# Norm sums by all-ones products on TensorE in a three-norm attention and feed-forward kernel

## What was changed

In the first norm TensorE sums 11 of the 16 blocks of x itself, by products with an all-ones 128 x 128 matrix in float32, which leave the sum on all partitions at once; GpSimd adds the other five, and one more pair of products adds those in. In the second and third norm GpSimd still adds all blocks and one pair of products replaces the sums and the spreading of the mean. The variance is taken before the sum over partitions: ScalarE squares the spread sums, VectorE subtracts them from acc_q, and eight small products give the sums by token. 1/std is multiplied into eight identity blocks side by side and spread by one pair of products. The centring reads the sum and scales it by -1/D in the same instruction. VectorE centres the first two blocks and splits a weight while it waits for the standard deviation. x comes in five pieces, the first two of two blocks, ahead of the constants; the squares of the first norm have four buffers instead of two. In the second norm the low-rank ("up") weights are split after the normalised blocks and not ahead of them. Left out below: semaphore names and counts that follow from it, and the last norm's own copy of the old code.

```diff
-        CONSTS = 7 * 16
+        CONSTS = 6 * 16
         V_ORDER = (0, 1, 5, 6, 2, 3, 4)
         V_BANK = [0, 1, 2, 3, 0, 1, 0]
         K_BANK = [2, 0, 2]
         HI_LO = ((0, 0), (0, 1), (1, 0))
+        X_PIECES = ((0, 2), (2, 4), (4, 8), (8, 12), (12, 16))
+        POOL_X = (2, 5, 8, 11, 14)
+        SUMS = len(POOL_X) - 1
+        SPREAD_SQUARE = (D / P) ** 0.5 / D
...
+            for n, (first_j, last_j) in enumerate(X_PIECES):
+                js = slice(first_j, last_j)
+                sp.dma_start(x[:, js, :], a["x"][:, js, :]).then_inc(x_loaded[n], 16)
             load_block(a["wq"], 0, 0)
             load_block(a["wq"], 1, 1)
+            sp.dma_start(ident32[:, :], a["ident32"]).then_inc(ident_loaded, 16)
...
-            pool.wait_ge(zeroed, 2)
-            for j in range(J):
-                pool.wait_ge(x_loaded[j // 4], 16)
-                add_sum(0, j, acc_s)
+            pool.wait_ge(x_loaded[x_piece(POOL_X[0])], 16)
+            for n, j in enumerate(POOL_X[1:]):
+                pool.wait_ge(x_loaded[x_piece(j)], 16)
+                if n:
+                    pool.wait_ge(sum_done, n)
+                nc.gpsimd.tensor_tensor(acc_s[:, :], acc_s[:, :] if n else blk(x, POOL_X[0]), blk(x, j), ALU.add)\
+                    .then_inc(sum_done, 1)
...
+            def mean_square(u, acc_s):
+                act.wait_ge(mean_spread, u + 1)
+                nc.scalar.activation(two(acc_s[:, :]), sco[:, :, 0:NH_TOK], ACT.Square, scale=SPREAD_SQUARE)\
+                    .then_inc(mean_sq, 1)
+
             def std(u):
-                act.wait_ge(var_ready, u + 1)
-                nc.scalar.activation(tok[0:NQ, 3, :], tok[0:NQ, 2, :], ACT.Sqrt, bias=eps[0:NQ, 0:1]).then_inc(std_ready, 1)
+                if u < 3:
+                    act.wait_ge(stat_ready, u + 1)
+                    nc.scalar.activation(tok[0:NQ, 3, :], pvo[0:NQ, 0:NB], ACT.Sqrt, bias=eps[0:NQ, 0:1],
+                                         scale=1.0 / D).then_inc(std_ready, 1)
...
+            act.wait_ge(eps_set, 2)
             for j in range(J):
-                act.wait_ge(x_loaded[j // 4], 16)
-                if j < 2:
-                    square_now(j, j, sq)
-                else:
-                    square(0, j, j % 2, sq)
+                act.wait_ge(x_loaded[x_piece(j)], 16)
+                if j > 3:
+                    act.wait_ge(sqsum_done, j - 3)
+                nc.scalar.activation((sq, yt)[j // 2 % 2][:, j % 2, :], blk(x, j), ACT.Square).then_inc(sq_ready, 1)
+            mean_square(0, acc_s)
             split_w(0, 0, 1, 0)
-            act.wait_ge(eps_set, 2)
             std(0)
...
-            std(1)
-
+            mean_square(1, acc_s)
             act.wait_ge(down_loaded, 16)
             nc.scalar.activation(down16[:, 0, :, :], down32[:, :, :], ACT.Copy, scale=WS).then_inc(down_hi, 1)
+            std(1)
+
+            split_y(1, J, yt)
+            split_f(1, 1)
...
+            mean_square(2, acc_s)
+            split_w(N_L + 1, 1, 3, ACC5)
...
-            def token_sums(u, acc_s, acc_q):
-
-                if u < 3:
-                    pe.wait_ge(sum_done, J * (u + 1))
-                pe.wait_ge(sqsum_done, J * (u + 1))
-                for k, src in list(enumerate((acc_s, acc_q)))[u == 3:]:
-                    for b in range(NB):
-                        mm = nc.tensor.matmul(pvo[0:NQ, k * NB + b:k * NB + b + 1], src[:, b * NQ:(b + 1) * NQ],
-                                              ones32[:, 0:1], start=True, stop=True)
+            def token_sums(u, acc_q):
+
+                for b in range(NB):
+                    mm = nc.tensor.matmul(pvo[0:NQ, b:b + 1], acc_q[:, b * NQ:(b + 1) * NQ], ones32[:, 0:1],
+                                          start=True, stop=True)
                 mm.then_inc(stat_ready, 1)
 
+            def sum_everywhere(src, first, last):
+                for h in range(2):
+                    mm = nc.tensor.matmul(sco[:, h, 0:NH_TOK], ones32[:, :], src[:, half(h)], start=first, stop=last)
+                return mm
+
             def stats(u, acc_s, acc_q):
 
-                pe.wait_ge(eps_set, 2)
-                token_sums(u, acc_s, acc_q)
                 if u == 0:
-                    pe.wait_ge(const_loaded, CONSTS)
-                pe.wait_ge(tok_mean, u + 1)
-                spread_tokens(0, sco, 0).then_inc(mean_spread, 1)
-                pe.wait_ge(tok_rstd, u + 1)
-                spread_tokens(4, acc, 2).then_inc(rstd_spread, 1)
+                    pe.wait_ge(eps_set, 2)
+                    for j in range(J):
+                        if j not in POOL_X:
+                            pe.wait_ge(x_loaded[x_piece(j)], 16)
+                            sum_everywhere(blk(x, j), j == 0, False)
+                    pe.wait_ge(sum_done, SUMS)
+                else:
+                    pe.wait_ge(sum_done, SUMS + J * u)
+                    pe.wait_ge(sqsum_done, J * (u + 1))
+                sum_everywhere(acc_s, u > 0, True).then_inc(mean_spread, 1)
+                pe.wait_ge(var_ready, u + 1)
+                token_sums(u, acc_q)
+                pe.wait_ge(rstd_rows, u + 1)
+                for h in range(2):
+                    mm = nc.tensor.matmul(acc[:, 2 + h, 0:NH_TOK], ones32[0:NQ, :], acc_q[0:NQ, half(h)], start=True, stop=True)
+                mm.then_inc(rstd_spread, 1)
...
-            def moments(u, turned=None):
-
-                dve.wait_ge(stat_ready, u + 1)
-                if u < 3:
-                    nc.vector.tensor_scalar(tok[0:NQ, 0:2, :], pvo[0:NQ, 0:2 * NB].rearrange("p (k b) -> p k b", k=2),
-                                            1.0 / D, None, ALU.mult).then_inc(tok_mean, 1)
-                else:
-                    nc.vector.tensor_scalar(tok[0:NQ, 1, :], pvo[0:NQ, NB:2 * NB], 1.0 / D, None, ALU.mult)
-                    dve.wait_ge(head_turned, 1)
-                    nc.vector.tensor_scalar(tok[0:NQ, 0, :], turned[:, :, EH], 1.0 / D, None, ALU.mult)\
-                        .then_inc(tok_mean, 1)
-                dve.wait_ge(tok_mean, u + 1)
+            def moments(u, acc_s, acc_q, xc, beside):
+
+                dve.wait_ge(mean_sq, u + 1)
+                dve.wait_ge(sqsum_done, J * (u + 1))
+                nc.vector.tensor_tensor(acc_q[:, :], acc_q[:, :], acc_s[:, :], ALU.subtract).then_inc(var_ready, 1)
+                for par in range(2):
+                    centre(par, par, xc)
+                beside()
+                dve.wait_ge(std_ready, u + 1)
+                nc.vector.reciprocal(tok[0:NQ, 4, :], tok[0:NQ, 3, :]).then_inc(tok_rstd, 1)
+                dve.wait_ge(tok_rstd, u + 1)
+                dve.wait_ge(ident_loaded, 16)
+                nc.vector.tensor_tensor(acc_q[0:NQ, :].rearrange("p (b t) -> p b t", t=NQ),
+                                        tok[0:NQ, 4, :].unsqueeze(2).to_broadcast([NQ, NB, NQ]),
+                                        ident32[0:NQ, 0:NQ].unsqueeze(1).to_broadcast([NQ, NB, NQ]),
+                                        ALU.mult).then_inc(rstd_rows, 1)
...
             def centre(m, par, xc):
-                nc.vector.tensor_tensor(two(xc[:, par, :]), two(blk(x, m)), sco[:, :, 0:NH_TOK], ALU.subtract)\
-                    .then_inc(xc_ready, 1)
+                nc.vector.scalar_tensor_tensor(two(xc[:, par, :]), sco[:, :, 0:NH_TOK], -1.0 / D, two(blk(x, m)),
+                                               ALU.mult, ALU.add).then_inc(xc_ready, 1)
...
-            weight_lo(0, 0, 1)
-            moments(0)
+                add_squares(0, j, j % 2, acc_q, (sq, yt)[j // 2 % 2])
+            moments(0, acc_s, acc_q, xc, lambda: weight_lo(0, 0, 1))
             normalise(0, 0, xc, yt)
...
+            def down_part():
+                dve.wait_ge(down_hi, 1)
+                d16 = down16[:, :, :, :].rearrange("p l j o -> p l (j o)")
+                split_lo(d16[:, 1], down32[:, :, :].rearrange("p j o -> p (j o)"), d16[:, 0], WS).then_inc(down_lo, 1)
+
+            moments(1, acc_s, acc_q, xc, down_part)
+            normalise(1, J, xc, yt)
+            weight_lo(N_F + 1, 1, 3)
+
+            dve.wait_ge(acc_done, ACC4 + 1)
+            nc.vector.tensor_scalar(two(ag32[0:NR + NG, :]), acc[0:NR + NG, 0:2, 0:NH_TOK], 1.0 / WS, None, ALU.mult)\
+                .then_inc(acc_evac, 1)
...
+            weight_lo(N_F + 2, 0, 3)
             dve.wait_ge(level_turned, 1)
             nc.vector.tensor_copy(two(lvT[0:NG, :]), sco[0:NG, :, 0:NH_TOK]).then_inc(level_kept, 1)
-            weight_lo(N_F + 2, 0, 3)
...
+            def beside_sums():
+                weight_lo(N_L + 1, 1, 3)
+                nc.vector.memset(maps[:, :, :, :, :], 0.0).then_inc(map_zero, 1)
+
+            moments(2, acc_s, acc_q, xc, beside_sums)
```

More of the change, by code:

```diff
@@ L165, in sem @@
             return ctx.enter_context(nc.semaphore(name))
-        const_loaded = sem("const_loaded")
-        x_loaded = [sem(f"x_loaded{n}") for n in range(4)]
```

(122 more changed lines are left out.)

## The computation

```python
def _layernorm(x, axis=-1, eps=1e-05):
    m = jnp.mean(x, axis=axis, keepdims=True)
    v = jnp.var(x, axis=axis, keepdims=True)
    return (x - m) / jnp.sqrt(v + eps)
...
    x = x + _L0_xattn_ref(_layernorm(x, axis=-1), ctx_4096, Wq, Wk, Wv, Wo)        # 16 heads of 96, 4 kv heads, keys from 722 context rows and 100 latents
    x = x + _L0_ffn_ref(_layernorm(x, axis=-1), W, b, A, B, gate_w, gate_b)         # dense 2048x2048 plus a low-rank part, its rank (8 to 64) chosen per token
    x = x + _L1_xattn_ref(_layernorm(x, axis=-1), ctx_4096, conv_w, bn_gamma, bn_beta)  # mask of the 60 largest of 100 channels, max and mean maps, a conv, gates
    x = x + _L1_ffn_ref(_layernorm(x, axis=-1), A, B, Wr, br)                       # 8 heads of rank 16, softmax router
```

## Where the time went without the edit

| what | value |
|---|---|
| median of 3 runs | 2322.93 us |
| profiled execution | 2325.53 us, span 2323.7 us, mean granted TensorE clock 0.946 |
| TensorE (PE) busy | 2041.1 us, 88% |
| VectorE (DVE) busy | 1621.9 us, 70% |
| ScalarE (ACT) busy | 689.4 us, 30% |
| GpSimd (POOL) busy | 699.7 us, 30% |
| chain that ended last | PE 73%, DVE 14%, issue 4%, POOL 4%, DMA 2%, ACT 2% |

### Its profile

One profiled execution on the slowest core, in us unless ns is written; L12 is line 12 of the kernel. 1 busy time (PEld: TensorE's weight loads), 2 busy tenths in 40 slices (PEclk: granted clock), 3 DMA queues, 4 the chain that ended last, 5 costly groups with the idle time before them and its releaser, 6 DMA issues.

```text
span 2323.7 us, 33507 instructions
## 1 busy us (share of the span) xinstructions
PE 2041.1 (88%) x11772; PEld 1182.8 (51%) x11772; DVE 1621.9 (70%) x4314; ACT 689.4 (30%) x1399; POOL 699.7 (30%) x566
## 2 busy tenths in 40 slices
PE   2799699999999999999999999899796899993177
PEld 2355355555555555555555555455454455552023
DVE  4877677887887878978878688587356342226774
ACT  3311312323224223232242232233233111114670
POOL 5400011324224233242242332122233210015590
PEclk9999899999999999999999999999897999996587
DMA  5163544324125333342342223544332121110002
GB/s 239 53 219 132 183 150 124 93 66 142 53 68 151 71 77 114 82 135 68 70 140 70 76 87 65 173 167 128 118 134 65 47 114 60 54 54 0 1 0 114
DMA packets 140995, 229.88 MB, mean 99 GB/s; under 512 B 69250, under 2 KB 94082, under 8 KB 136322
## 3 DMA queue, kind: packets, MB, share of 16 engines
q1 hardware_dynamic: 136260, 220.04, 30.6%
q0 software_dynamic: 4608, 8.20, 1.4%
HBM read 191.89 MB, written 26.21 MB: 94 GB/s over the span
## 4 chain that ended last, share of the span: by engine, by line
PE 73%; DVE 14%; issue 4%; POOL 4%; DMA 2%; ACT 2%; DVEq 0%; SPq 0%; POOLq 0%; ACTq 0%
PE acc L1127 16%; PE acc L1086 16%; PE acc L1140 11%; PE acc L1241 8%; PE acc L1152 5%; PE stp L1199 4%; PE pvo L1214 4%; DVE over L1569 4%; PE sco L1179 2%; POOL acc_s L618 2%; POOL y L627 1%; DVE maps L1945 1%; PE sco L1225 1%; PE acc L1330 1%; POOL xc L742 1%
## 5 line engine op out<-in xcount | busy, mean ns | idle before, releaser
L1569 DVE TENSOR_SCALAR_CACHE_REDUCE over<-t,best 128x622 f16<-128x622 f32 x640 | 521.7, 852 | 0.9
L1086 PE MATMUL acc<-y,w 128*128 128x400 f16 x2688 | 462.4, 334 | 17.9 <-POOL y L627 15.8
L1127 PE MATMUL acc<-c,wkv 128*128 128x411 f16 x2304 | 429.5, 339 | 20.4 <-DMA c<-latent_split 20.4
L648 POOL TENSOR_TENSOR p<-p,p 128x400 f16<-128x400 f32 (+1 forms) x224 | 218.9, 977 | 675.0 <-ACT p L873 674.6
L1086 PEld LDWEIGHTS acc<-y,w 128*128 128x128 f16 x2688 | 262.3, 98 | 215.3 <-POOL y L627 17.5
L1140 PE MATMUL acc<-wkv,c 128*128 128x384 f16 (+1 forms) x1920 | 345.8, 333 | 0.0
L1127 PEld LDWEIGHTS acc<-c,wkv 128*128 128x128 f16 x2304 | 223.1, 98 | 199.5 <-issue 28.4
L871 ACT ACTIVATE p<-stp 128x400 f32<-128x400 f32 (+1 forms) x224 | 112.5, 502 | 649.8 <-PE stp L1199 647.0
L1140 PEld LDWEIGHTS acc<-wkv,c 128*128 128x128 f16 (+1 forms) x1920 | 189.2, 101 | 131.6 <-issue 18.9
L618 POOL TENSOR_TENSOR acc_s<-acc_s,x 128x800 f32<-128x800 f32 x48 | 92.2, 1920 | 349.0 <-DVE x L1821 260.3
L1661 DVE TENSOR_REDUCE head_max<-sco 100x1 f32<-100x822 f32 x128 | 129.3, 1010 | 73.2 <-PE sco L1179 72.7
(11 more groups left out here) (221 smaller groups left out, 2602.1 us busy)
## 6 DMA issues: line engine op xcount, KB each, us to landing
t<-ctx SPq DMA_DIRECT2D x64, 722.0 KB, 4.4
c<-ctx SPq DMA_DIRECT2D x128, 361.0 KB, 3.8
w_a<-wo SPq DMA_DIRECT2D x32, 768.0 KB, 4.4
w<-w SPq DMA_DIRECT2D x16, 1024.0 KB, 4.7
w<-wq SPq DMA_DIRECT2D x12, 1024.0 KB, 6.7
x<-x SPq DMA_DIRECT2D x5, 1600.0 KB, 10.9
latent_split<-y SPq DMA_DIRECT2D x2, 3200.0 KB, 16.0
c<-latent_split SPq DMA_DIRECT2D x16, 400.0 KB, 6.5
```

Source lines behind the costliest of these rows:

```text
L648: nc.gpsimd.tensor_tensor(p16[0:w, k % 4, 1, :], p32[0:w, k % 2, :], p16[0:w, k % 4, 0, :], ALU.subtract).then_inc(plo_done, 1)
L1086: mm = nc.tensor.matmul(acc[0:rows, bank + h, 0:NH_TOK], wb[:, l, j, :], rhs[:, j, r, half(h)], start=(j == 0 and l == 0 and r == 0), stop ...
L1127: mm = nc.tensor.matmul(acc[:, K_BANK[m] + h, 0:SH], wkv[:, l, j, m * P:(m + 1) * P], c16[:, r, j, half(h, SH)], start=(j == 0 and l == 0 ...
L1569: nc.vector.tensor_scalar(over[:, side, :], t32[:, 2 * (q % TR) + side, NQ:NC], lst[:, side, probe:probe + 1], None, ALU.is_gt, ALU.add, a ...
```

## Timing with the edit

New time over old: 0.9842, so faster.

The changed kernel takes 2285.6 us (median of 4 runs, 2283.95 to 2287.7) against 2322.5 us (4 runs), a ratio of 0.9842 with a 95% interval of 0.9826 to 0.9857: 36.9 us faster. The profiled execution has a span of 2284.9 us, 38.8 less than before, at a mean granted clock of 0.948. TensorE is busy 2040.5 us, as long as before (2041.1). The second norm lies in the 31st of the 40 slices of the profile before, and that slice shows TensorE 60% busy (the 70% belongs to slice 29).

A forecast was written before the change was run, and what follows sets the result against it. The prediction took a serial chain at the three norms, with TensorE nearly idle, to bound the kernel. Its terms summed as 2322.9 - 21 - 10.5 - 1.5 = 2290 us, range 2283 to 2304.

The forecast's parts named there:

- GpSimd's sum of x no longer ends the first norm's input: First norm: taking GpSimd's sums off the path starts scaling near 34 us instead of 55.3, 21 us off the path.
- The cost of the float32 products: First norm: a 400-column product takes 1.5 or 0.8 us by clock level; the 22 over x end near 23 us.
- The chain behind the sums: First norm: last pair 1.5, square 1, subtraction 1, token sums 3, reciprocal and rows 1.3, spreading 1.5 to 3 us.
- the small products that sum by token: First norm, chain behind the sums: the token sums take 3 us.
- the weight split on VectorE: First norm: it runs on VectorE until about 31 us, ahead of the reciprocal and rows.
- The pair that spreads 1/std: First norm, end of the chain: spreading takes 1.5 to 3 us.
- The second norm: right in size and in cause: Second norm: 24 us from last add to first scaling, mostly low-rank memsets and splits, become about 13.5; about 10.5 us go.
- the moved work would fit in a wait of 14.97 us for the gate products: After the second norm: moved splits, about 10 us of VectorE, land in its 14.97 us wait and cost nothing.
- The third norm: Third norm: statistics chain no shorter, but a weight split leaves the next pair's path: 1 to 2 us gained.
- only shifted: Everything behind the serial chain at the three norms, the attention stage included, only shifts.
- TensorE stays at the low clock through the products over x: First norm: the 22 products would take 33 us, first scaling start near 49 us, and the time be about 2305.
- the added float32 work costs granted clock in the long stage: Long product stage: two per cent of TensorE's 2041 busy us makes 40 us, 2331 in all; slower by over 0.2%: 0.02.

## Afterwards

### Why the prediction was right, and where it was off

The measured 2285.6 us lie inside the forecast range of 2283 to 2304, 4.4 us under the forecast 2290. Of the gain, 20.70 us lie in the first norm, 10.12 in the second and 2.28 in the third. The steps one by one.

**The main cause is that GpSimd's sum of x no longer ends the first norm's input, and it was called.** Before, sixteen adds of GpSimd ended at 42.2 us while the squares were summed at about 27; the forecast was a first scaling near 34 us, 21 us earlier, and it came at 34.61, 20.70 us earlier. With GpSimd summing all sixteen blocks and everything else of the change kept, the first scaling came at 48.66 us and the kernel took 2300.2 us. So of the 20.70 us 14.05 come with TensorE's products over x, 12.55 us as the sum is complete earlier, and 1.50 us as TensorE, busy up to then, ran the closing pair of products in 1.51 us in place of 3.01. The other 6.65 us are the earlier start (5.24 in place of 8.25 us) and the faster and fewer adds of GpSimd (fifteen of 2.0 us in place of sixteen of 2.1), which that kernel still has; why an add is faster there stays open. With x in four equal pieces the first scaling of the changed kernel was 1.84 us later, so part of the early start is the small first piece. GpSimd takes 1.87 us or more for a 128 x 800 add in these traces and VectorE 0.99, so GpSimd ends last as soon as each adds all blocks. The Trainium skill, page "GPSIMD Engine Reference", section 3.1, has a two-input float32 add on GpSimd at 1.96 times VectorE's time for 2048 elements in a partition. The traces agree nearly, with 1.89 times for 800.

**The cost of the float32 products was read nearly right.** The forecast took 1.5 us at the low clock level and 0.8 at the high one for a product of 400 columns, slow at first and fast after, with an end near 23 us. Measured: the 22 products, 44 instructions, took 17.68 us from 5.42 us on, and the closing pair behind them began at 22.94. In the first 4 us six instructions ran, from 13.40 to 22.90 us 29, 0.33 us each, so 0.66 us for a product at 2.4 GHz and about twice that at 1.2 GHz. In a row they are thus a little cheaper than forecast; a lone pair took 1.51 us at the high level and 3.04 at the low one, close to the forecast price. The Trainium skill, page "FP8 and Floating Point Precision", section "TensorE Precision Notes", counts four passes for a true float32 product. This trace agrees: a float16 product of 400 columns takes 0.169 us (96 of them in 16.24 us), four times that are 0.68 us, an estimate with the page's four passes, and 0.66 us were measured.

**The chain behind the sums held as a whole, with one term too large.** The forecast had 3 us for the small products that sum by token; they took 1.57 us at the high clock level. It cost nothing, as the reciprocal waits for the weight split on VectorE either way, which ended at 30.3 us, forecast for 31. The pair that spreads 1/std took 3.04 us, the upper end of the forecast 1.5 to 3: TensorE had been idle for 3.56 us before it, and the granted clock was 0.50.

**The second norm: right in size and in cause.** Forecast 10.5 us, measured 10.12 (24.03 to 13.91 us from the last add to the first scaling). With the order of the low-rank splits alone changed on the old kernel, that distance was 14.56 us and the kernel took 2312.26 against 2323.02 us, ratio 0.9959 (0.9944 to 0.9975). So 9.47 us come from the order and 0.65 us from the all-ones statistics. That the moved work would fit in a wait of 14.97 us for the gate products also held, but with only 0.67 us to spare, as VectorE also waited 4.00 us for ScalarE between the 9.1 us of moved work; one more weight split, moved ahead of the copy that follows the level products, even gave 0.47 us.

**The third norm: the step was slightly mis-sized.** The forecast was that its statistics are no shorter, as a weight split now stands before the reciprocal, and that 1 to 2 us come from that split leaving the path of the next pair of blocks. The first scaling did come 0.57 us later after the last block (15.73 against 15.16 us). From the third pair of blocks on, everything is 2.28 us earlier. With the split put back to its old place it was 0.79 us earlier than before, so moving the split gave 1.49 us, inside the forecast, and the statistics 0.79, which the forecast had at nothing; together they are above the forecast 1 to 2. The 1.49 us are less than the path was shortened by: VectorE, now ahead, waits 0.56 us for GpSimd between the second and the third pair.

**The 4.30 us that the forecast did not have** lie in the attention stage between the first two norms, which the change doesn't touch; the forecast took it to be only shifted. Its length in six profiled executions was 1698.3 us before and 1690.4 in the old kernel with the late splits, the same instructions up to there; and 1694.0, 1693.3, 1698.8 and 1693.4 us in the changed kernel and its three variants (GpSimd summing all blocks, the third norm's split put back, x in four pieces). The same old program differs by 7.9 us between two executions, so the 4.30 us can't be put down to the change. In all six TensorE runs the same 9442 instructions there, but it is busy with them for 1607.4 us before, 1601.4 in the old kernel with late splits and 1601.9 in the changed kernel: the difference lies in the pace of TensorE, and where it was looked at closely, in the clock after a short idle time, shown below. The stretches that the change does touch add up to 20.70 + 10.12 + 0.47 + 2.28 = 33.6 us, which would give 2322.5 - 33.6 = 2288.9 us, within 1.1 us of the forecast; the timed gain is 33.2 to 40.4 us by the interval of the ratio. The other 3.3 us of the measured 2285.6 come from no stretch that the change touches, and as far as these runs show they are chance.

**Neither of the two dangers came.** One was that TensorE stays at the low clock through the products over x (2305 us): it had risen by about 11 us, when the weight loads came closer together. The other was that the added float32 work costs granted clock in the long stage (2331 us): the mean granted clock was 0.946 before and 0.948 after, and with GpSimd summing all blocks and TensorE idle until 35.49 us it was 0.950, no more than one execution differs from another (0.944 to 0.950 in the kernel before).

### What to carry to other kernels

Where several engines share a reduction, look at which one ends last and give part of its blocks to an engine that idles there: TensorE with an all-ones matrix sums over partitions and leaves the result everywhere, at 1.33 us a block of 128 x 800 float32 when it is at its high clock. The form of the statistics behind the sum was worth under 1 us in each norm (nothing in the first with TensorE idle before it, 0.65 in the second, 0.79 in the third); the order of work that is not needed yet, moved from a bare serial stretch into a wait that the trace shows, was worth 9.5 us in the second norm. When a stretch that a change doesn't touch differs by a few us, compare its length over all runs before giving it a cause.

### What the runs showed of the hardware that was not expected

After the same idle time of 3.47 us at the same place in the program, TensorE's next eighteen products took 4.79 us in one execution and 3.11 us in the other. The windows of the kernel before around it (length, PE busy, granted clock, DMA share, GB/s), and then the rows of TensorE before and after:

```profile
1140.00:1145.00 5.00, 1.53 (x10) 1.00 0.13 25
1145.00:1150.00 5.00, 5.00 (x21) 0.66 0.32 123
1150.00:1155.00 5.00, 5.00 (x30) 1.00 0.25 50
```

```profile
1143.85 0.53 PE L1179 MATMUL sco<-kT_odd,q_odd 96*100 96x411 f16 x2 [3.47 <-DVE o L1686]
1144.31 4.79 PE L1140 MATMUL acc<-wkv,c 128*54 128x384 f16 x18
```

```profile
1121.86 0.53 PE L1212 MATMUL sco<-kT_odd,q_odd 96*100 96x411 f16 x2 [3.47 <-DVE o L1735]
1122.32 3.11 PE L1173 MATMUL acc<-wkv,c 128*54 128x384 f16 x18
```

Before, the clock fell to the lower of its two levels, 1.2 GHz, for part of the window after 1145 us (mean 0.66); in the changed kernel it stayed at 2.4 GHz. Three places, of 1.2, 1.7 and 1.3 us, make up nearly all of the 4.30 us; the mean granted clock over them was 0.95, 0.96 and 0.92 before and 0.97, 1.00 and 0.96 after, and between them the two timelines keep their distance within 0.3 us. The Trainium skill, page "TensorE: Matmul & The Clock Gate", section "What's actually happening", says that the moment of the clock's rise is not tied to the kernel and differs between runs of one kernel. The spread of 1690.4 to 1698.3 us for the same instructions agrees. Only the place shown was followed instruction by instruction; for the other two the clock is read from the means above.

At the very start of the changed kernel the granted clock is listed as 1.00 although the pace of the products is that of the low level: six instructions in 3.98 us, 0.66 us each, against 0.33 later.

```profile
5.40:9.40 4.00, 3.98 (x6) 1.00 1.03 437
...
13.40:22.90 9.50, 9.50 (x29) 1.00 1.00 422
...
31.50:34.60 3.10, 3.04 (x4) 0.50 1.03 407
```

The pace, not the clock's column, tells the level there. Later the column follows the pace: the four instructions from 31.5 us on, behind 3.56 us of idle time, are listed at 0.50 and take 0.76 us each.
